# A two-layer graph network on one core: the output layer of pairs 0 to 12 added up in PSUM, with ScalarE writing the start value and copying the sum out

## The chip, the core and the metric

The kernel runs on one core of one Trainium2 chip. The core has five engines with a queue of their own each: TensorE (PE; its weight loads are shown apart as PEld), VectorE (DVE), ScalarE (ACT), GpSimd (POOL) and SyncE (SP, which here only issues transfers). Each works through its queue in the order in which the program was written, and they wait for one another on semaphores. The metric is the device time of one execution in microseconds, the median of several runs.

## The reference

32 graphs of 256 nodes with 128 features go through two layers, each followed by a residual and a layer norm. All is float32.

```
# layer 0 (x, adj):  conv branch, message branch, GRU gates
h      = relu(bn2(conv17(relu(bn1(conv1(x))))) + x)
A      = exp(-dist(s)) * adj;   msg = relu(x @ w_msg.T + b_msg);   x_nmp = A @ msg
r, z, n = gates of concat(h, x_nmp) and x
x      = layernorm(x + (1 - z) * n + z * x)

# layer 1 (x, adj)
h = (1 + eps) * x + adj @ x
h = relu(h @ W1 + b1)                 # 128 -> 256
x = layernorm(x + h @ W2 + b2)        # 256 -> 128: the output layer, the residual and the bias
```

The change is in the last line: the sum x + h @ W2 + b2.

## The kernel before

**Tiles.** Two graphs form a pair, so there are 16 pairs of 512 nodes; a tile of one pair is 128 partitions x 512 float32. PSUM is used as eight banks of 128 x 512, named CV, A1, DA, DB, GR, GNH, GNI and GZ.

**Loop.** The main loop runs over i = 0 to 14 in every engine's block; "block i" is one pass of it. Block i holds layer 0 of pair i, and layer 1 of pair i - 1 under the number n = i. The 17-tap convolution is done for two pairs (a "quad") at a time and is spread over two blocks, so even and odd blocks differ and two blocks make a period. Nothing is scheduled by a tool: the order of each queue is the order of the lines.

**Layer 1 of number n, by engine.** GpSimd's `half_means` and `scale_shift` (L611 to L617) finish the statistics of the first layer norm; ScalarE's `ln1_apply` (L869) writes the state `x1`; TensorE's `aggregate` (L1745) forms (1 + eps) x + adj x in bank A1; ScalarE's `agg_first` (L875) and VectorE's `agg_second` (L1272, semaphore `h_ready`) split it into a high and a low part; TensorE's `gin_hidden` and ScalarE's `gin_relu` (L885, L887) make the 256 hidden features; TensorE's `gin_out` (L1822) multiplies by W2 into A1 again (`gin_done`). Meanwhile GpSimd's `add_b2` (L622) puts x1 + b2 into `x1b` (`x1b_ready`). VectorE's `ln2_residual` (L1279) reads both and writes `y2` = A1 + x1b (`y2_ready`); in the next block VectorE takes the statistics of y2 (`ln2_tiles`, L1253), and the next `aggregate` may overwrite A1. Tiles x1b, y2 and the two output tiles lie in one SBUF tensor, `late`.

**When add_b2 runs.** GpSimd's loop holds `add_b2` back on purpose. In even blocks it waits for an early step of the convolution's transform on VectorE, in odd blocks for the last one:

```
if i % 2 == 0 and q + 1 < QUADS:
    pool.wait_ge(v_step, STEPS * (q + 1) + 2)
elif i % 2 == 1 and q + 1 < QUADS:
    pool.wait_ge(v_ready, 4 * (q + 1) + 3)
add_b2(i)
```

The second wait ends with the third `v_pair` of VectorE (L1093).

**The gates and the state.** TensorE's `conv_gates` ends the gate sums. ScalarE's `reset_gate` (L840) takes r out of bank GR; VectorE's `new_gate` (L1230, L1233) follows, then ScalarE's tanh of the new gate (L846), GpSimd's x - n (L666), and VectorE's `state_out` (L1238, L1240, semaphore `y_ready`), whose result TensorE turns in `turn_y` (L1785). After L846 ScalarE has `relu_msg` (L774, L780) and `seed_x` (L753), which copies x of a later pair into bank GZ, where TensorE's `last_tap` (L1653) adds the 17th tap of the convolution. That is the same idea as in the change: ScalarE writes a start value into a bank, and TensorE adds to it. `last_tap` stands right behind `turn_lr` (L1690) at the head of each block from 2 to 13. ScalarE's `copy_rows` (L789) at the head of a block feeds TensorE's `distances` (L1707).

## Time and profile before

| what | value |
| --- | --- |
| runs | 400.62 us median of 3 (400.19 to 401.86) |
| the profiled execution | 400.23 us, of which the span is 398.4 us |
| instructions | 7049 |
| TensorE busy | 380.7 us (96%) |
| VectorE busy | 354.8 us (89%) |
| ScalarE busy | 277.8 us (70%) |
| GpSimd busy | 193.9 us (49%) |
| mean granted clock of TensorE | 0.996 of full speed |

Times inside the span are counted from its start. A row gives a start and a length; an instruction's length goes on past the start of the next one on its engine, since its end is the end of its writes, so what an instruction takes up in its queue is the distance between two starts. A bracket at the end of a row is the idle time before it and what ended that. Between the profiled execution's own time and its span lie 1.8 us that no row shows.

### The profile page before, as it was taken

The numbers are of one execution on the slowest core, as the hardware profiler recorded it, in microseconds if no ns is written. First come the engines' busy times: TensorE is split into PE (matmuls) and PEld (weight loads), VectorE is DVE, ScalarE is ACT, GpSimd is POOL, SyncE is SP. The second block draws the span as 40 slices with busy tenths as digits, with TensorE's granted clock in tenths as the row PEclk, the third lists the DMA queues.
The fourth block names the chain that finished last, engine by engine and source line by source line (L and its number), as shares of the span: only waits on it lengthen the run. The fifth ranks groups of instructions, "written<-read, shape, count | busy, mean of one in ns | idle before, by whom it ended". The sixth has DMA issues, their size and how long they took to land.

```text
span 398.4 us, 7049 instructions
## 1 busy us (share of the span) xinstructions
PE 380.7 (96%) x2296; PEld 329.7 (83%) x2296; DVE 354.8 (89%) x744; ACT 277.8 (70%) x554; POOL 193.9 (49%) x364
## 2 busy tenths in 40 slices
PE   7999998999999999999999999999999999999984
PEld 6898887898888888888889888888889887878753
DVE  6889989899989998999989998999989997895885
ACT  2656465677877788777887788877887777757263
POOL 6372034382635627382645727282644726281624
PEclk9999999999999999999999999999999999999998
DMA  8922121120404021220403012303002020000001
GB/s 226 230 35 41 41 48 33 27 54 27 81 26 81 26 40 42 48 60 29 80 28 79 28 30 51 80 2 78 3 26 56 26 54 0 28 0 29 0 27 53
DMA packets 66442, 19.46 MB, mean 49 GB/s; under 512 B 59700, under 2 KB 66247, under 8 KB 66279
## 3 DMA queue, kind: packets, MB, share of 16 engines
q1 hardware_dynamic: 66110, 17.77, 19.2%
q10 hardware_dynamic: 168, 1.12, 0.8%
q0 software_dynamic: 128, 0.13, 0.5%
q8 instruction: 18, 0.29, 0.3%
q14 instruction: 18, 0.14, 0.1%
HBM read 14.82 MB, written 4.19 MB: 48 GB/s over the span
## 4 chain that ended last, share of the span: by engine, by line
DVE 45%; PE 32%; issue 10%; ACT 7%; POOL 3%; DMA 1%; SPq 1%; DVEq 0%; ACTq 0%
PE ps L1525 5%; PE ps L1745 5%; PE ps L1527 5%; PE ps L1526 5%; DVE yc L1155 5%; DVE st L1247 3%; DVE yT L1240 2%; DVE r_t L1238 2%; POOL rstd L615 2%; DVE g L1104 2%; DVE st L1253 2%; DVE r_t L1230 2%; DVE r_t L1233 2%; ACT x L869 2%; DVE amask_lo L1213 2%
## 5 line engine op out<-in xcount | busy, mean ns | idle before, releaser
L1525 PE MATMUL ps<-v_hi,w_hi 128*128 128x256 f32 x236 | 72.9, 309 | 1.5 <-DVE w_lo L1080 0.6
L1526 PE MATMUL ps<-v_lo,w_hi 128*128 128x256 f32 x236 | 67.3, 285 | 0.0
L1527 PE MATMUL ps<-v_hi,w_lo 128*128 128x256 f32 x236 | 67.2, 285 | 0.0
L666 POOL TENSOR_TENSOR r_t<-xT,r_t 128x512 f32<-128x512 f32 x15 | 19.2, 1281 | 92.4 <-ACT r_t L846 92.4
L1525 PEld LDWEIGHTS ps<-v_hi,w_hi 128*128 128x128 f32 x236 | 44.5, 188 | 4.1 <-DVE w_lo L1080 1.2
L1526 PEld LDWEIGHTS ps<-v_lo,w_hi 128*128 128x128 f32 x236 | 44.5, 188 | 1.2
L1527 PEld LDWEIGHTS ps<-v_hi,w_lo 128*128 128x128 f32 x236 | 44.6, 189 | 0.0
L622 POOL TENSOR_TENSOR late<-x,b_row 128x512 f32<-128x512 f32 x14 | 18.2, 1298 | 36.1 <-DVE v_t L1093 36.1
L628 POOL TENSOR_TENSOR adjT<-adjT,diag 128x512 f32<-128x512 f32 x16 | 20.8, 1300 | 28.5 <-DVE yT L1240 28.5
L1155 DVE SCALAR_TENSOR_TENSOR yc<-m_pm,ls,yc 128x512 f32<-128x512 f32 x48 | 34.6, 762 | 0.0
L1745 PE MATMUL ps<-adjT,x 128*128 128x256 f32 x128 | 31.1, 385 | 3.1 <-ACT x L869 1.6
L615 POOL TENSOR_TENSOR rstd<-var,minus_half 128x4 f32<-128x4 f32 x29 | 33.9, 1169 | 0.0
L1822 PE MATMUL ps<-gin,hidden 128*128 128x128 f32 x256 | 31.4, 275 | 0.4 <-ACT hidden L887 0.4
L1822 PEld LDWEIGHTS ps<-gin,hidden 128*128 128x128 f32 x256 | 30.0, 192 | 0.8 <-ACT hidden L887 0.6
L1745 PEld LDWEIGHTS ps<-adjT,x 128*128 128x128 f32 x128 | 23.1, 190 | 8.9 <-ACT x L869 4.2
L895 ACT ACTIVATE late<-late,shift,rstd 128x128 f32<-128x128 f32 x60 | 24.6, 483 | 2.2 <-POOL shift L617 2.2
L869 ACT ACTIVATE x<-ps,shift,rstd 128x128 f32<-128x128 f32 x56 | 21.1, 458 | 6.7 <-POOL shift L617 6.4
L814 ACT ACTIVATE v_hi<-v_t 128x552 fp32r<-128x552 f32 (+1 forms) x32 | 19.5, 610 | 8.5 <-DVE v_t L1093 8.3
L797 ACT ACTIVATE ps<-ps 128x1024 f32<-128x1024 f32 x16 | 16.1, 1009 | 12.3 <-PE ps L1707 12.3
L1127 DVE TENSOR_TENSOR v_lo<-v_t,v_hi 128x552 fp32r<-128x552 f32 (+1 forms) x32 | 21.1, 660 | 1.7 <-ACT v_hi L814 1.5
L1525 PE MATMUL ps<-x_hi,w_hi 128*128 128x512 f32 x48 | 20.4, 425 | 0.0
L1525 PE MATMUL ps<-xc_hi,w_hi 128*128 128x512 f32 x48 | 19.7, 410 | 0.6 <-DVE xc_lo L1168 0.6
(233 smaller groups left out, 1191.4 us busy)
## 6 DMA issues: line engine op xcount, KB each, us to landing
adj_sq<-in_adj_dram SPq DMA_DIRECT2D x64, 128.0 KB, 2.8
out_dram<-late SPq DMA_DIRECT2D x15, 256.0 KB, 2.1
x_in<-in_x_dram SPq DMA_DIRECT2D x48, 64.0 KB, 2.4
late<-in_L_gnn_conv_w_dram ACTq DMA_DIRECT2D x1, 1088.0 KB, 5.4
x_in<-in_x_dram SPq DMA_DIRECT2D x4, 256.0 KB, 5.7
ih_nat<-in_L_gnn_w_ih_dram SPq DMA_DIRECT2D x1, 384.0 KB, 4.0
gin<-in_L_gnn_W_dram SPq DMA_DIRECT2D x2, 128.0 KB, 3.5
out_dram<-late SPq DMA_DIRECT2D x2, 128.0 KB, 2.1
```

The costliest lines, as they stand in the source:

```text
L615: pool.tensor_tensor(rstd[:, slots], var[:, slots], minus_half[:, slots], ALU.pow).then_inc(ln_rstd, 1)
L628: pool.tensor_tensor(at, at, diag[:].unsqueeze(1).unsqueeze(1).to_broadcast([P, 2, BP, P]), ALU.add)\
L814: act.activation(v_hi[:, vs, :], v_t[:, vs, :], ACT.Copy).then_inc(v_hi_ready, 1)
L869: ins = act.activation(x1[:, t, :], ps[:, bank, t * P:(t + 1) * P], ACT.Identity, bias=shift[:, t:t + 1], scale=rstd[:, t:t + 1])
L895: ins = act.activation(out_tile(i)[:, t, :], y2[:, t, :], ACT.Identity, bias=shift[:, TILES + t:TILES + t + 1], scale=rstd[:, TILES + t:TI ...
L1127: dve.tensor_tensor(v_lo[:, vs, :], v_t[:, vs, :], v_hi[:, vs, :].bitcast(F32), ALU.subtract)\
L1155: ins = dve.scalar_tensor_tensor(sums(q, p1), pm, ls[:, p1, a:a + 1], sums(q, p1), ALU.mult, ALU.add)
L1525: pe.matmul(dst, w_hi[:, block_, :], moving_hi, start=start, stop=False)
L1526: pe.matmul(dst, w_hi[:, block_, :], moving_lo, start=False, stop=False)
L1527: return pe.matmul(dst, w_lo[:, block_, :], moving_hi, start=False, stop=stop)
L1745: ins = pe.matmul(ps[:, bank, k * N:(k + 1) * N].rearrange("c (p n) -> c p n", p=2), stationary[:, 2 * k + t, :], columns, start=(t == 0), ...
L1822: ins = pe.matmul(ps[:, bank, t * P:(t + 1) * P], hidden[:, h, t * P:(t + 1) * P], gin2[:, h, :], start=(h == 0 and not added), stop=(h == 1),
```

## The change

For n = 1 to 13 (`out_in_psum`), that is pairs 0 to 12, VectorE's `ln2_residual` goes. ScalarE gets two instructions. `seed_out(n)` waits for `x1b_ready` (GpSimd) and `h_ready` (VectorE has read A1 for the last time), and copies x1b into A1; `gin_out` of TensorE waits for it (`out_seeded`) and adds the product to what is there. `copy_y2(n)` waits for `gin_done` and copies A1 to y2. In even blocks `seed_out` stands ahead of `conv_first`, in odd blocks between `copy_minus` and `reset_gate`; `copy_y2` stands at the head of the next block, ahead of `copy_rows`. In `aggregate` only the first matmul into A1 carries the start flag. Pairs 13 to 15 are as before.

```diff
@@ -294,6 +294,7 @@
         msg_ready = sem("msg_ready")
         rows_ready = sem("rows_ready")
         msg_seeded = sem("msg_seeded")
+        out_seeded = sem("out_seeded")
         last_seeded = sem("last_seeded")
         amask_hi_ready = sem("amask_hi_ready")
         s_copied = sem("s_copied")
@@ -399,6 +400,10 @@
         def message(i):
             return i + 2 if i + 2 < PAIRS else None
 
+
+        def out_in_psum(n):
+            return 1 <= n <= PAIRS - 3
+
         def ln_slots(i):
             return BOTH_SLOTS if i >= 2 else LN1_SLOTS
 
@@ -764,6 +769,16 @@
                 act.wait_ge(hidden_ready, k - 2)
                 act.activation(msg_tiles, msg_row[:].unsqueeze(1).to_broadcast([P, TILES, SW]), ACT.Copy)\
                     .then_inc(msg_seeded, 1)
+
+            def seed_out(n):
+
+                act.wait_ge(x1b_ready, n)
+                act.wait_ge(h_ready, n)
+                act.activation(ps[:, A1, :].rearrange("c (t f) -> c t f", t=TILES), x1b, ACT.Copy).then_inc(out_seeded, 1)
+
+            def copy_y2(n):
+                act.wait_ge(gin_done, n)
+                act.activation(y2, ps[:, A1, :].rearrange("c (t f) -> c t f", t=TILES), ACT.Copy).then_inc(y2_ready, 1)
 
             def relu_msg(k):
                 if k < SEEDED:
@@ -941,6 +956,8 @@
             for i in range(PAIRS - 1):
                 q, even = i // 2, i % 2 == 0
                 ahead = q + 1 if not even and q + 1 < QUADS else None
+                if out_in_psum(i - 1):
+                    copy_y2(i - 1)
                 if i >= 1:
                     copy_rows(i)
                 if ahead is not None:
@@ -999,6 +1016,8 @@
                 if head(i) is not None and head(i) < DIRECT:
                     shift_x(head(i))
                 if even:
+                    if out_in_psum(i):
+                        seed_out(i)
                     conv_first(i)
                 if i >= 1:
                     gin_relu(i)
@@ -1008,6 +1027,8 @@
                     copy_rows(PAIRS - 1)
                 if ahead is not None:
                     copy_minus(ahead, 1)
+                if not even and out_in_psum(i):
+                    seed_out(i)
                 if i == 0:
                     act.wait_ge(setup_done, 1)
                 if i == 0:
@@ -1427,7 +1448,7 @@
                     turn_adj(1)
                 if i >= 1 and message(i) is not None and in_parts(message(i)):
                     message_second(message(i))
-                if i >= 1:
+                if i >= 1 and not out_in_psum(i):
                     ln2_residual(i)
 
 
@@ -1738,12 +1759,15 @@
                 for g, bank, done in ((GATE_R, GR, r_done), (GATE_N, GNI, n_done), (GATE_Z, GZ, z_done)):
                     gate_product(bank, FROM_CONV, g, xc_hi, xc_lo, False, True).then_inc(done, 1)
 
-            def batch_products(piece, bank, stationary, moving):
+            def batch_products(piece, bank, stationary, moving, clear_once=False):
+
                 for k in range(piece[0], piece[0] + piece[1]):
                     for t in range(2):
                         columns = moving[:, t, :].rearrange("m (p b n) -> m b p n", p=2, b=BP)[:, k]
                         ins = pe.matmul(ps[:, bank, k * N:(k + 1) * N].rearrange("c (p n) -> c p n", p=2),
-                                        stationary[:, 2 * k + t, :], columns, start=(t == 0), stop=(t == 1))
+                                        stationary[:, 2 * k + t, :], columns,
+                                        start=(t == 0 and not (clear_once and k > 0)), stop=(t == 1),
+                                        skip_group_check=clear_once)
                 return ins
 
             def neighbours(i):
@@ -1798,7 +1822,7 @@
                         pe.wait_ge(x_ready, NATURAL)
                     else:
                         pe.wait_ge(y2_ready, i)
-                batch_products(piece, bank, x1, adjT[i % 2]).then_inc(agg_done, 1)
+                batch_products(piece, bank, x1, adjT[i % 2], clear_once=out_in_psum(n)).then_inc(agg_done, 1)
 
             def gin_hidden(n, i):
                 pe.wait_ge(gin_split, 1)
@@ -1831,7 +1855,10 @@
                 if piece != WHOLE:
                     pe.wait_ge(tail_hidden_ready, n - PAIRS + 1)
                     pe.wait_ge(last_seeded, n - PAIRS + 1)
-                out_tiles(out_bank(piece), tile_range(piece), added=(piece != WHOLE)).then_inc(gin_done, 1)
+                if piece == WHOLE and out_in_psum(n):
+                    pe.wait_ge(out_seeded, n)
+                out_tiles(out_bank(piece), tile_range(piece), added=(piece != WHOLE or out_in_psum(n)))\
+                    .then_inc(gin_done, 1)
 
             pe.wait_ge(ident_ready, 1)
 
```

The queue of ScalarE at the end of odd block 5 and the head of block 6, before (L840 is `reset_gate`, L753 `seed_x`, L789 `copy_rows`):

```order
202 L765 ACTIVATE ps<-msg_row 128x4x132 [waits hidden_ready]
203 L820 ACTIVATE m_minus<-ps 128x256 [waits pm_ready,minus_done]
204 L840 ACTIVATE r_t<-ps,b_rs 128x512 [waits r_done]
205 L814 ACTIVATE v_hi<-v_t 128x552 [waits plus_done,v_ready]
206 L844 ACTIVATE z_t<-ps,b_zs 128x512 [waits z_done]
207 L846 ACTIVATE r_t<-r_t,cols 128x512 [waits w_ready]
208 L774 ACTIVATE msg_pre<-ps 128x4x3 [waits lr_built,msg_done]
209 L780 ACTIVATE msg_hi<-ps 128x512 [waits xn_done]
210 L753 ACTIVATE ps<-xT 128x512 [waits z_tanh,x_squared]
211 L789 ACTIVATE left<-ps 24x2x128 [waits dist_done,lr_turned]
```

The same place of the changed kernel, whose lines have other numbers (L855 is `reset_gate`, L777 `seed_out`, L781 `copy_y2`):

```order
210 L770 ACTIVATE ps<-msg_row 128x4x132 [waits hidden_ready]
211 L835 ACTIVATE m_minus<-ps 128x256 [waits pm_ready,minus_done]
212 L777 ACTIVATE ps<-late 128x512 [waits h_ready,x1b_ready]
213 L855 ACTIVATE r_t<-ps,b_rs 128x512 [waits r_done]
214 L829 ACTIVATE v_hi<-v_t 128x552 [waits plus_done,v_ready]
215 L859 ACTIVATE z_t<-ps,b_zs 128x512 [waits z_done]
216 L861 ACTIVATE r_t<-r_t,cols 128x512 [waits w_ready]
217 L789 ACTIVATE msg_pre<-ps 128x4x3 [waits lr_built,msg_done]
218 L795 ACTIVATE msg_hi<-ps 128x512 [waits xn_done]
219 L758 ACTIVATE ps<-xT 128x512 [waits z_tanh,x_squared]
220 L781 ACTIVATE late<-ps 128x512 [waits gin_done]
221 L804 ACTIVATE left<-ps 24x2x128 [waits dist_done,lr_turned]
```

One instruction has come in ahead of the reset gate, with two waits, and one ahead of `copy_rows`.

The queue of VectorE from the end of block 5 into block 6, before (L1219 is `message_second`, L1279 `ln2_residual`, L1238 and L1240 `state_out`):

```order
264 L1219 SCALAR_TENSOR_TENSOR msg_lo<-ps,msg_hi 128x512 [waits xn_done,msg_ready]
265 L1279 TENSOR_TENSOR late<-ps,late 128x512 [waits x1b_ready,gin_done]
266 L1238 SCALAR_TENSOR_TENSOR r_t<-z_t,r_t 128x512 [waits d_ready,z_tanh]
267 L1240 SCALAR_TENSOR_TENSOR yT<-xT,r_t 128x512 [waits e_ready]
268 L1253 BN_STATS st<-late 128x6 [waits y2_ready]
```

And in the changed kernel:

```order
260 L1240 SCALAR_TENSOR_TENSOR msg_lo<-ps,msg_hi 128x512 [waits xn_done,msg_ready]
261 L1259 SCALAR_TENSOR_TENSOR r_t<-z_t,r_t 128x512 [waits d_ready,z_tanh]
262 L1261 SCALAR_TENSOR_TENSOR yT<-xT,r_t 128x512 [waits e_ready]
263 L1274 BN_STATS st<-late 128x6 [waits y2_ready]
```

`state_out` now stands right behind `message_second`; nothing else has moved on VectorE, and on TensorE the order is the same, with one more wait ahead of each `gin_out`.

## Rows read from the trace of the kernel before

**Rows 1.** The page's busy time of each engine, its share and instructions.
```profile
PE 380.7 (96%) x2296; PEld 329.7 (83%) x2296; DVE 354.8 (89%) x744; ACT 277.8 (70%) x554; POOL 193.9 (49%) x364
```
**Rows 2.** Windows view, one period from 208.71 to 253.69 us: busy time by engine.
```profile
sum 44.98, PE 44.76 PEld 38.71 DVE 42.07 ACT 34.80 POOL 23.45; mean PE 22.38 PEld 19.35 DVE 21.03 ACT 17.40 POOL 11.72
```
**Rows 3.** The page's chain that ended last, shares of the span by engine.
```profile
DVE 45%; PE 32%; issue 10%; ACT 7%; POOL 3%; DMA 1%; SPq 1%; DVEq 0%; ACTq 0%
```
**Rows 4.** Groups by line and form: busy us, mean ns of one | idle before.
```profile
L1822 PE MATMUL ps<-gin,hidden 128*128 128x128 f32 x256 | 31.4, 275 | 0.4 <-ACT hidden L887 0.4
...
L1671 PE MATMUL ps<-msgse,xT 128*128 128x132 f32 x128 | 17.0, 276 | 0.0
...
L1279 DVE TENSOR_TENSOR late<-ps,late 128x512 f32<-128x512 f32 x15 | 10.2, 682 | 2.2 <-PE ps L1822 2.2
...
L753 ACT ACTIVATE ps<-xT 128x512 f32<-128x512 f32 x12 | 7.2, 602 | 0.0
```
**Rows 5.** Timeline, end of odd block 9: start us, length us, instruction [idle before].
```profile
251.62 0.44 DVE L1093 SCALAR_TENSOR_TENSOR v_t<-ev 128x276 f32<-128x276 f32 x1
...
252.14 1.30 POOL L622 TENSOR_TENSOR late<-x,b_row 128x512 f32<-128x512 f32 x1 [4.93 <-DVE v_t L1093]
...
252.97 0.69 ACT L840 ACTIVATE r_t<-ps,b_rs 128x512 f32<-128x512 f32 x1 [1.16 <-PE ps L1527]
```
**Rows 6.** Timeline, from block 9 into even block 10.
```profile
255.90 0.59 ACT L780 ACTIVATE msg_hi<-ps 128x512 fp32r<-128x512 f32 x1
256.38 0.60 ACT L753 ACTIVATE ps<-xT 128x512 f32<-128x512 f32 x1
...
256.01 1.28 POOL L666 TENSOR_TENSOR r_t<-xT,r_t 128x512 f32<-128x512 f32 x1 [2.57 <-ACT r_t L846]
...
256.74 0.25 PEld L1690 LDWEIGHTS ps<-ident,lr 128*128 128x128 f32 x2
257.05 0.30 PEld L1653 LDWEIGHTS ps<-hs,hh_nat 128*128 128x128 f32 x2
...
257.13 0.68 DVE L1279 TENSOR_TENSOR late<-ps,late 128x512 f32<-128x512 f32 x1
257.73 0.68 DVE L1238 SCALAR_TENSOR_TENSOR r_t<-z_t,r_t 128x512 f32<-128x512 f32 x1
...
258.96 0.28 PE L1527 MATMUL ps<-v_hi,w_lo 128*128 128x256 f32 x1
259.19 0.66 PE L1785 MATMUL ps<-ident,yT 128*128 128x128 f32 x4
```
**Rows 7.** Timeline, end of odd block 1.
```profile
70.86 1.30 POOL L622 TENSOR_TENSOR late<-x,b_row 128x512 f32<-128x512 f32 x1 [6.20 <-DVE v_t L1093]
...
71.97 0.69 ACT L840 ACTIVATE r_t<-ps,b_rs 128x512 f32<-128x512 f32 x1 [1.16 <-PE ps L1527]
```
**Rows 8.** Timeline, from block 13 into block 14.
```profile
345.94 1.27 POOL L666 TENSOR_TENSOR r_t<-xT,r_t 128x512 f32<-128x512 f32 x1 [2.58 <-ACT r_t L846]
...
347.59 0.68 DVE L1238 SCALAR_TENSOR_TENSOR r_t<-z_t,r_t 128x512 f32<-128x512 f32 x1
...
349.05 0.66 PE L1785 MATMUL ps<-ident,yT 128*128 128x128 f32 x4 [0.41 <-DVE yT L1240]
```
**Rows 9.** Timeline, from even block 8 into odd block 9.
```profile
234.25 1.28 POOL L666 TENSOR_TENSOR r_t<-xT,r_t 128x512 f32<-128x512 f32 x1 [7.83 <-ACT r_t L846]
...
235.97 0.68 DVE L1238 SCALAR_TENSOR_TENSOR r_t<-z_t,r_t 128x512 f32<-128x512 f32 x1
...
236.21 0.77 ACT L789 ACTIVATE right<-ps 24x256 fp32r<-24x256 f32 x2
...
237.43 0.42 PEld L1785 LDWEIGHTS ps<-ident,yT 128*128 128x128 f32 x4 [0.17 <-DVE yT L1240]
238.01 0.53 PEld L1707 LDWEIGHTS ps<-right,left 24*128 24x128 f32 x4 [0.17 <-issue]
```
**Rows 10.** Timeline, ScalarE in even block 8, behind `ln2_apply`.
```profile
228.40 0.63 ACT L827 ACTIVATE xc_hi<-yc 128x512 fp32r<-128x512 f32 x1 [1.70 <-DVE yc L1163]
```

## The prediction

> **What bounds the kernel now.** I read the busy times first. TensorE is busy 380.7 of 398.4 us, VectorE 354.8, ScalarE 277.8 [rows 1]. VectorE looks loaded and ScalarE looks free, which is the invitation to this change. The chain that ended last seems to say the same: 45% of it lies on VectorE, 32% on TensorE [rows 3]. The windows view of one period of two blocks corrects that: in 44.98 us TensorE is busy 44.76, so it stands idle for 0.22 us, while VectorE has 2.9 us free and ScalarE 10.2 [rows 2]. Two engines are tied: VectorE's results come just in time for a TensorE that hardly waits. Time can then only be won by the few tenths of a microsecond that TensorE waits, and is lost by anything that comes late for it. So the question is not how much work leaves VectorE but what reaches TensorE earlier, and what later.
>
> Two places where TensorE is served just in time matter here. At the head of a block it wants the start value that ScalarE's L753 writes: in block 10 that copy ends at 256.38 + 0.60 = 256.98, and `last_tap` L1653 loads at 257.05, directly behind the L1690 load that ended at 256.99 [rows 6]. There is no slack at all. Twelve matmuls later it wants y: the last L1527 starts at 258.96, and L1785 at 259.19, where the matmuls before stood 0.12 apart, so some 0.11 us are waited for y [rows 6]. The same wait into an odd block reads 0.17 us at the weight load [rows 9].
>
> **What leaves VectorE.** Thirteen of fifteen L1279, 682 ns each [rows 4]; in the queue one takes up 0.60 us, from its start at 257.13 to that of L1238 at 257.73 [rows 6]. That is 13 x 0.60 = 7.8 us of VectorE. What does it bring to TensorE? L1238, the next in the queue, also waits for GpSimd's L666. Into an even block L666 ends at 256.01 + 1.28 = 257.29 [rows 6], into an odd one at 234.25 + 1.28 = 235.53, where L1238 starts at 235.97 [rows 9]. So y comes at most 0.4 us earlier, not 0.60, and TensorE only waited 0.1 to 0.17 for it: before that it has its convolution matmuls to do. The layer-norm statistics that follow read what TensorE turned, so they too come only that much earlier. I take 0.12 us for each of the six passages from an even into an odd block (n = 2 to 12): 0.7 us gained.
>
> The Trainium skill, page "Perfetto Trace Analysis", section "Optimizing Scalar/DVE Operations", says that where VectorE is saturated, moving work to ScalarE may pay. The period's 2.9 us of free VectorE and 0.22 us of idle TensorE speak against it here; what it would give is the second rival.
>
> **What comes to TensorE and ScalarE, where hidden.** The output matmuls add to a bank that ScalarE has filled. The nearest rows are L1671, which does just that with 276 ns each, and L1822 with 275 [rows 4]: no cost. `copy_y2` and `seed_out` are copies of 128x512 like L753, 602 ns [rows 4]. In the queue L753 started 0.48 us behind the L780 before it [rows 6], so I take 0.52 between 0.48 and 0.60. `seed_out` of even blocks meets 1.70 us in which ScalarE waits for VectorE ahead of L827 [rows 10]: no cost. `copy_y2` pushes back `copy_rows`, whose last copy ended at 236.21 + 0.77 = 236.98 and which TensorE first needs at 238.01 [rows 9]: 1.0 us of cover for 0.5 us. If that cover were gone, it would be up to 0.5 us a block.
>
> **The new wait.** In an odd block `seed_out` stands ahead of the reset gate and waits for `x1b`. GpSimd makes it late there, since it waits for VectorE's third pair of transforms: L1093 ends at 252.06, L622 runs from 252.14 to 253.44 [rows 5]. ScalarE, idle since 251.81, until now takes up the reset gate L840 at 252.97, the moment TensorE has it ready [rows 5]. Now it stands at `seed_out` until 253.44, and everything behind that in its queue stands too. With 0.06 us for the hop (L1093 to L622 took 0.08) and 0.52 for the copy, L840 starts at 254.02: **1.05 us late**. Behind it come VectorE's L1230 and L1233, then ScalarE's L846, which waits for L1233, then L780 and L753 at 255.90 and 256.38 [rows 6]. From 252.97 on these are 3.4 us of dependent steps, each taken up within 0.1 to 0.2 us of the one before, so the start value for `last_tap` is 1.05 us late as well. TensorE has enough to do until L1690 and then waits: about 1.00 us. `gin_out` itself is not held up, since the bank is seeded at about 254.1, and its matmuls begin near 255.1.
>
> How much is kept? y moves less than 1.05: L666 ends at 258.34, L1238 starts near 258.4 instead of 257.73, so y is 0.7 late, and TensorE, 1.0 late, no longer waits the 0.11 for it. That leaves 0.89 us a passage. The work behind it goes by TensorE's turned y and matmuls, which are all late by the same, so nothing gives it back.
>
> The pattern repeats in all seven odd blocks 1 to 13. In block 1 L622 ends at 72.16, which makes L840 start at 72.74 instead of 71.97 [rows 7]: 0.75 us. Blocks 3, 5, 7, 9 and 11 are as block 9: 5 x 0.89 = 4.45 us. Behind block 13 there is no start value to write, but TensorE already waits 0.41 us for y; L666 would end at 347.21 + 1.05 = 348.26, L1238 start at 348.31 instead of 347.59 [rows 8]: 0.72 us.
>
> **Sum.** 0.75 + 4.45 + 0.72 = 5.9 us lost, 0.7 us gained: 5.2 us slower. Against the profiled execution's own 400.23 us this makes 405.4; that execution lies 0.4 under the median of the runs, 400.62, so on the scale of the medians it is **405.8 us**. The unknown prices move it a little: 0.48 us for the copy and no hop give 0.10 less in each of seven blocks (-0.7), 0.60 us for the copy and 0.08 for the hop 0.10 more (+0.7).
>
> **Rivals.**
> 1. *The wait costs nothing, only the gain is left.* This needs x1b a full 1.05 us sooner against the reset gate, for instance because VectorE, relieved of 0.6 us, reaches its third pair earlier. Then about 0.12 us in each of twelve passages is won: 1.3 to 1.5 us, 399.2 us. Against it: in odd blocks VectorE's way to L1093 goes by TensorE's sums, and the overlap of L622 and L840 reads alike in all seven blocks, though their VectorE loads differ. Chance 0.05.
> 2. *VectorE alone is the bound* and all of its 7.8 us come off: 392.8 us. The 45% of the chain speak for it, the 0.22 us of idle TensorE in a period against it. Chance 0.03.
> 3. *TensorE makes up for it.* If the wait at L1653 is only partly kept (another 0.5 us of slack in the row from the reset gate to L753, or waits of TensorE later in the block that vanish), each odd block costs 0.3 us instead of 0.9: about 1.5 us slower, 402.1 us. Chance 0.07.
> 4. *ScalarE's queue is filled.* Into even blocks `copy_y2` comes on top of the 1.05 us: `copy_rows` then ends near 260.0, and `distances` wants it near 260.7. If the copies or their hops take 0.7 us more, TensorE waits again, some 0.5 us in each of seven blocks: 409.3 us. Chance 0.10.
>
> The forecast keeps 0.75. A measurement of this kernel can tell about 0.5%, 2 us, from no change. Slower by more than that are the forecast, rival 4 and a part of rival 3: 0.87. Within it lie rival 1 and the rest of rival 3: 0.09. Faster: rival 2 and a little: 0.04. The range reaches from 403.2, between rival 3 and the forecast, to 408.4, below rival 4.
>
> **What would show it.** In the changed profile: L840's successor (`reset_gate`) in odd blocks with no idle time of its own and `seed_out` with 1.6 us of idle time ahead of it, ended by GpSimd's `add_b2`, seven times; the even ones ended by nothing. TensorE idle for about 0.9 us ahead of `last_tap` in blocks 2, 4 to 12, and 1.1 us ahead of `turn_y` in block 14. The period 45.8 us instead of 45.0; VectorE busy 8.9 us less in all, ScalarE 15.7 us more. The prediction is wrong if the period is shorter than 45.0, if `seed_out` finds x1b ready, or if TensorE's new wait stands elsewhere, ahead of `distances` or `gin_out`.

## The result and the profile after

The changed kernel takes 407.04 us (median of 4 runs, 404.89 to 408.08), the kernel before 401.15 (4 runs, 400.19 to 401.86): a ratio of 1.0144, 95% interval 1.0118 to 1.017. The same file, run again beside others, took 405.45 us (5 runs, 405.06 to 406.70) against 401.03: 1.0121, interval 1.01 to 1.0143. Slower, by 4.4 to 5.9 us. The profiled execution took 404.89 us with a span of 403.1 at a mean granted clock of 0.998, 4.7 us more than the span of 398.4 before.

The page's busy times, which answer to [rows 1], and its chain by engine, which answers to [rows 3]:

```profile
PE 379.4 (94%) x2296; PEld 329.4 (82%) x2296; DVE 347.6 (86%) x731; ACT 289.0 (72%) x580; POOL 193.1 (48%) x364
...
PE 68%; DVE 15%; issue 5%; ACT 5%; POOL 4%; DMA 1%; DVEq 0%; SPq 0%; POOLq 0%; ACTq 0%
```

VectorE lost 7.2 us of work and ScalarE took up 11.2. TensorE has as much to do as before and takes longer over it, so it now waits. The chain has moved from VectorE to TensorE, which says only that of two tied engines the other is now followed first: it has become slower all the same.

The windows view of one period, here from block 7's reset gate to block 9's, answers to [rows 2]:

```profile
sum 45.65, PE 44.53 PEld 38.65 DVE 41.12 ACT 36.58 POOL 23.44; mean PE 44.53 PEld 38.65 DVE 41.12 ACT 36.58 POOL 23.44
```

45.65 us in place of 44.98, and TensorE idle for 1.12 in place of 0.22. The waits view (engine, tile and line of the waiting instruction, what ended the wait, us in total, times, longest) names where:

```profile
ACT ps L777 <- POOL late L627: 11.3, 7, 1.7
...
PE ps L1674 <- issue: 4.9, 6, 0.9
```

L777 is `seed_out`, held seven times by GpSimd's `add_b2` (L627), once for each odd block. L1674 is `last_tap`, with 4.9 us in six places. The profile names no releaser for that wait ("issue"); `last_tap` waits for three semaphores, the start value's among them. The timeline from block 9 into block 10 shows what is done just ahead of it (start us, length us, instruction, idle time before it), and answers to [rows 5, 6]:

```profile
253.81 0.44 DVE L1114 SCALAR_TENSOR_TENSOR v_t<-ev 128x276 f32<-128x276 f32 x1
...
254.33 1.30 POOL L627 TENSOR_TENSOR late<-x,b_row 128x512 f32<-128x512 f32 x1 [4.92 <-DVE v_t L1114]
...
255.67 0.60 ACT L777 ACTIVATE ps<-late 128x512 f32<-128x512 f32 x1 [1.67 <-POOL late L627]
...
256.21 0.67 ACT L855 ACTIVATE r_t<-ps,b_rs 128x512 f32<-128x512 f32 x1
...
256.91 0.69 DVE L1251 SCALAR_TENSOR_TENSOR r_t<-r_t,ghn 128x512 f32<-128x512 f32 x1 [1.51 <-ACT r_t L855]
...
259.60 0.60 ACT L758 ACTIVATE ps<-xT 128x512 f32<-128x512 f32 x1
260.12 0.60 ACT L781 ACTIVATE late<-ps 128x512 f32<-128x512 f32 x1
...
260.30 0.69 PE L1674 MATMUL ps<-hs,hh_nat 128*128 128x256 f32 x2 [0.87 <-issue]
...
262.30 0.60 PE L1809 MATMUL ps<-ident,yT 128*128 128x128 f32 x4
```

Read it from above. `add_b2` ends at 255.63 and `seed_out` starts 0.04 later. The reset gate L855 comes behind it at 256.21 with no idle time of its own, and VectorE, which before had waited 0.48 us for it, waits 1.51. The start value (L758) ends at 260.20, and TensorE, idle for 0.87 us, takes up `last_tap` at 260.30. `copy_y2` (L781) stands behind the start value and delays nothing that TensorE wants here. The turn of y (L1809) has no idle time any more. Behind block 13 there is no start value to wait for; TensorE there waits for y, 1.16 us where it was 0.41 [rows 8]:

```profile
353.72 0.66 PE L1809 MATMUL ps<-ident,yT 128*128 128x128 f32 x4 [1.16 <-DVE yT L1261]
```

One measure serves all experiments below: the step from the start of one block's reset gate on ScalarE to the next one's, since it leaves out start-up and tail. The median over the blocks in the middle, from block 2 to block 12, is given for the five steps from an even into an odd block and the five from an odd into an even one:

| kernel | block 0 to 1 | even to odd | odd to even | block 13 to 14 | gate 0 to gate 14 |
|---|---|---|---|---|---|
| before | 21.02 | 21.81 | 23.17 | 22.51 | 314.46 |
| changed | 21.77 | 22.67 | 22.98 | 22.24 | 318.97 |

The first reset gate starts at 50.95 us before and 51.10 after, and from the gate of block 14 to the end it is 33.0 in both. So the 4.7 us of the span are the 4.5 of the loop and 0.15 of start-up.

One step of the changed kernel stands out that the medians leave out. From block 11 to 12 it takes 23.33 us, where the other four from an odd into an even block take 22.94 to 22.98; before it was 23.17 there, as in most of the others. In block 12 VectorE stands idle between two of its own operations, which it does not in block 10 (VectorE's L1176 and L1184 in blocks 10 and 12):

```profile
274.42 1.40 DVE L1176 SCALAR_TENSOR_TENSOR yc<-m_pm,ls,yc 128x512 f32<-128x512 f32 x2
275.92 0.49 DVE L1184 SCALAR_TENSOR_TENSOR yc<-ps,bn_scale,yc 128x256 f32<-128x256 f32 x1
...
320.09 1.40 DVE L1176 SCALAR_TENSOR_TENSOR yc<-m_pm,ls,yc 128x512 f32<-128x512 f32 x2
321.94 0.48 DVE L1184 SCALAR_TENSOR_TENSOR yc<-ps,bn_scale,yc 128x256 f32<-128x256 f32 x1 [0.46 <-DVE yc L1176]
```

The same 0.45 us stand at this place, and cost some 0.35 us, in all seven profiles of kernels with thirteen pairs changed, and in none of the other five (0.10 to 0.11 us there). So it comes with the change, and its cause is open.

### The profile page after: what moved, and what is told of

Read it like the earlier page. It is cut to its first block, busy times and chain, and to the rows that moved or that the text cites. A ratio compares the mean times of both kernels' runs of the same rounds, so it can differ in the third digit from the quotient of the medians.

```text
span 403.1 us, 7062 instructions
## 1 busy us (share of the span) xinstructions
PE 379.4 (94%) x2296; PEld 329.4 (82%) x2296; DVE 347.6 (86%) x731; ACT 289.0 (72%) x580; POOL 193.1 (48%) x364
## 3 DMA queue, kind: packets, MB, share of 16 engines
q10 hardware_dynamic: 168, 1.12, 0.8%
## 4 chain that ended last, share of the span: by engine, by line
PE 68%; DVE 15%; issue 5%; ACT 5%; POOL 4%; DMA 1%; DVEq 0%; SPq 0%; POOLq 0%; ACTq 0%
PE ps L1546 12%; PE ps L1548 11%; PE ps L1547 11%; PE ps L1767 7%; PE ps L1846 6%; PE ps L1692 3%; PE ps L1674 3%; POOL rstd L620 2%; PE ps L1809 2%; DVE st L1268 2%; ACT x L884 2%; PE ps L1800 2%; DVE yc L1176 2%; DMA conv_nat<-in_L_gnn_conv_w_dram 1%; PE ps L1802 1%
## 5 line engine op out<-in xcount | busy, mean ns | idle before, releaser
L627 POOL TENSOR_TENSOR late<-x,b_row 128x512 f32<-128x512 f32 x14 | 18.2, 1297 | 36.0 <-DVE v_t L1114 36.0
L1176 DVE SCALAR_TENSOR_TENSOR yc<-m_pm,ls,yc 128x512 f32<-128x512 f32 x48 | 33.7, 743 | 0.0
L1251 DVE SCALAR_TENSOR_TENSOR r_t<-r_t,ghn 128x512 f32<-128x512 f32 x15 | 10.3, 689 | 13.3 <-ACT r_t L855 13.3
L1674 PE MATMUL ps<-hs,hh_nat 128*128 128x256 f32 x48 | 16.9, 433 | 4.9 <-issue 4.9
```

The lines of the kernel that those rows point to most:

```text
L1176: ins = dve.scalar_tensor_tensor(sums(q, p1), pm, ls[:, p1, a:a + 1], sums(q, p1), ALU.mult, ALU.add)
L1674: return pe.matmul(ps[:, GZ, b * N:(b + 1) * N].rearrange("c (p m) -> c p m", p=2), tap, hs[:, at:at + N].rearrange("c (m p) -> c p m", p= ...
```

## The experiments

The theory was: the loss is `seed_out`'s wait for x1b in odd blocks, ahead of the reset gate, and the relief of VectorE is worth only a few tenths of a microsecond a block. Against it stood that VectorE alone is the bound, that ScalarE's queue is too full (`copy_y2`), and that the start value, held up by an awkward order, is the only thing late. Ratios are to the kernel before, run on the same chip.

| run | median (range, runs), us | before, us | ratio (95% interval) |
|---|---|---|---|
| change in even blocks only | 399.52 (398.81 to 400.04, 5) | 400.71 | 0.9973 (0.9956 to 0.9989) |
| x1b made earlier | 399.39 (399.12 to 400.86, 10) | 400.71 | 0.9974 (0.9963 to 0.9985) |
| odd `seed_out` behind the reset gate | 398.58 (398.16 to 399.04, 4) | 400.71 | 0.9949 (0.9934 to 0.9964) |
| before, with the wait alone | 405.11 (404.50 to 405.60, 4) | 400.71 | 1.0111 (1.0095 to 1.0126) |
| before, residual sums left out | 398.60 (398.20 to 399.59, 5) | 401.03 | 0.9948 (0.9930 to 0.9966) |
| before, x1b made earlier | 401.25 (400.67 to 402.14, 10) | 401.03 | 1.0011 (0.9998 to 1.0023) |
| the change again | 405.45 (405.06 to 406.70, 5) | 401.03 | 1.0121 (1.0100 to 1.0143) |
| y2 copied twice | 406.16 (405.56 to 406.31, 4) | 401.48 | 1.0103 (1.0073 to 1.0133) |
| start value ahead of the message | 407.04 (406.30 to 409.79, 4) | 401.48 | 1.0141 (1.0106 to 1.0176) |
| `seed_out` behind the gate, again | 398.55 (398.33 to 399.78, 6) | 401.48 | 0.9924 (0.9902 to 0.9947) |

The steps of the same runs, from their profiled executions:

| run | block 0 to 1 | even to odd | odd to even | block 13 to 14 | gate 0 to gate 14 |
|---|---|---|---|---|---|
| change in even blocks only | 21.02 | 21.65 | 23.17 | 22.52 | 312.99 |
| x1b made earlier | 21.93 | 21.65 | 23.00 | 22.24 | 313.15 |
| odd `seed_out` behind the reset gate | 21.03 | 21.65 | 22.99 | 22.24 | 312.21 |
| before, with the wait alone | 21.24 | 22.31 | 23.16 | 22.27 | 317.80 |
| before, residual sums left out | 21.01 | 21.65 | 22.99 | 22.20 | 312.28 |
| before, x1b made earlier | 21.91 | 21.78 | 23.16 | 22.50 | 314.88 |
| y2 copied twice | 21.81 | 22.68 | 23.00 | 22.25 | 319.65 |
| start value ahead of the message | 21.80 | 22.78 | 23.07 | 22.30 | 319.91 |
| the change again | 21.77 | 22.69 | 22.98 | 23.13 | 320.83 |
| `seed_out` behind the gate, again | 21.00 | 21.65 | 23.01 | 22.31 | 312.72 |

**The change in even blocks only.**

```diff
         def out_in_psum(n):
-            return 1 <= n <= PAIRS - 3
+            return 2 <= n <= PAIRS - 3 and n % 2 == 0
...
                 if piece == WHOLE and out_in_psum(n):
-                    pe.wait_ge(out_seeded, n)
+                    pe.wait_ge(out_seeded, n // 2)
```

> The changed kernel with only the even numbers n = 2 to 12 in PSUM; odd n go back to VectorE. Theory 'new wait' (the loss comes only from the seed that stands ahead of the reset gate in odd blocks and waits for x1b): no such wait is left, six passages win about 0.16 us each, so 1.0 us faster than the kernel before, about 400.1 us, idle of TensorE ahead of last_tap gone. Theory 'filled queue' (the added ScalarE instructions themselves cost, wherever they stand): six of thirteen pairs still pay 0.4 us each, about 403.5 us. Theory 'VectorE is the bound': 6 x 0.60 us less, about 397.5 us.

399.52 us, 0.6 below what I expected, and the step from even to odd is 21.65 where the kernel before has 21.81. With the odd blocks as before, the change wins 0.16 us for each pair that it treats. By the steps all of the loss lies with the odd ones, apart from the 0.35 us of block 12, which this kernel does not have.

**Two ways to take the odd wait away.** The first lets GpSimd add the bias before VectorE's third pair of transforms is done, by leaving out what holds it back:

```diff
                     if i % 2 == 0 and q + 1 < QUADS:
                         pool.wait_ge(v_step, STEPS * (q + 1) + 2)
-                    elif i % 2 == 1 and q + 1 < QUADS:
-                        pool.wait_ge(v_ready, 4 * (q + 1) + 3)
                     add_b2(i)
```

> The changed kernel, but GpSimd's add_b2 of odd blocks no longer waits for VectorE's third pair of transforms, so x1b is ready about 5 us sooner; both ScalarE instructions stay where they are. 'New wait': the seed finds x1b ready and fits into ScalarE's 1.16 us of idle time ahead of the reset gate; thirteen small gains are left, about 1.5 to 2 us faster than before, 399.2 us. 'Filled queue': as slow as the change or nearly, 405 us or more. A third outcome: GpSimd's early sum (1.3 us) delays something of GpSimd or VectorE in odd blocks, then 0.1 to 0.5 us a period are lost again, 400 to 403 us.

The second leaves GpSimd as it is and puts the odd `seed_out` behind the reset gate and the first transform in ScalarE's queue:

```diff
                 if ahead is not None:
                     copy_minus(ahead, 1)
-                if not even and out_in_psum(i):
-                    seed_out(i)
...
                 if ahead is not None:
                     v_first(ahead, 2)
+                if not even and out_in_psum(i):
+                    seed_out(i)
                 update_gate(i)
```

> The changed kernel with the seed of odd blocks moved behind the reset gate, ahead of the update gate; x1b is as late as before. 'New wait': the reset gate starts when TensorE has it, as in the kernel before; the seed delays the update gate's tanh by about 0.3 us, which nobody waits for yet; about 1.5 us faster than before, 399.6 us. 'Filled queue': as many instructions in the queue between reset gate and start value, so as slow as the change, 406 us.

Both are faster than before, 399.39 us (0.2 above the expected value) and 398.58 us (1.0 below it). With the whole change and no wait, the steps are 21.65 and 22.99: the relief is worth 0.16 us a step into odd blocks and 0.18 into even ones. The timeline of the second, ScalarE in odd block 9, shows where the new copy finds its place:

```profile
250.90 1.30 POOL L627 TENSOR_TENSOR late<-x,b_row 128x512 f32<-128x512 f32 x1 [4.93 <-DVE v_t L1114]
...
251.73 0.69 ACT L855 ACTIVATE r_t<-ps,b_rs 128x512 f32<-128x512 f32 x1 [1.15 <-PE ps L1548]
252.32 0.66 ACT L829 ACTIVATE v_hi<-v_t 128x552 fp32r<-128x552 f32 x1
...
252.87 0.59 ACT L777 ACTIVATE ps<-late 128x512 f32<-128x512 f32 x1
...
253.39 0.68 ACT L859 ACTIVATE z_t<-ps,b_zs 128x512 f32<-128x512 f32 x1
253.97 0.72 ACT L861 ACTIVATE r_t<-r_t,cols 128x512 f32<-128x512 f32 x1
```

The reset gate is taken up 1.15 us after ScalarE came free, as before (1.16 in [rows 5]). x1b is there at 252.20, and `seed_out` at 252.87 waits for nothing. The copy is hidden because VectorE works on the reset gate's result meanwhile. In the first variant the reset gate has 0.66 us of idle time left where it had 1.16: the copy goes into that gap, which shows the gap is large enough for the copy and not for the wait and the copy. That variant pays once, in block 1 (21.93 against 21.02), of which more below.

**The wait without the change.** On the kernel before, ScalarE gets the wait for x1b and nothing else:

```diff
                 if ahead is not None:
                     copy_minus(ahead, 1)
+                if not even and i <= PAIRS - 3:
+                    act.wait_ge(x1b_ready, i)
```

> The kernel before, with nothing moved to PSUM, but ScalarE waits for x1b ahead of the reset gate in the odd blocks 1 to 13. It tells the wait's share of the loss from that of the copy behind it. 'New wait': the reset gate starts 0.53 us late instead of 1.05 us (0.25 us in block 1), and TensorE loses what is over its slack and its wait for y, about 0.4 us in each of seven blocks: 2.5 us slower than before, 403.6 us. 'Filled queue': no instruction is added, so no loss, 401 us.

405.11 us, more than expected. Its waits and its timeline in block 9 and 10:

```profile
ACT r_t L840 <- POOL late L622: 11.3, 7, 1.7
```

```profile
256.50 0.69 ACT L840 ACTIVATE r_t<-ps,b_rs 128x512 f32<-128x512 f32 x1 [1.64 <-POOL late L622]
...
260.61 0.69 PE L1655 MATMUL ps<-hs,hh_nat 128*128 128x256 f32 x2 [0.32 <-issue]
...
262.72 0.42 PEld L1787 LDWEIGHTS ps<-ident,yT 128*128 128x128 f32 x4 [0.17 <-DVE yT L1242]
```

The step into odd blocks grows by 0.50 us (22.31 against 21.81) and the step out of them does not shrink (23.16). I had taken it that TensorE, later by the wait, would no longer wait its 0.11 us for y. It still does, 0.17 us at the weight load: with the residual sum still on VectorE, y is late by as much as everything else. This prices the parts: from 21.65 without the wait to 22.67 in the change are 1.02 us; 0.50 are the wait alone, which leaves 0.52 for the copy that stands between the wait and the reset gate. What the loop lost here, 3.34 us, is 3.20 in the steps into the seven odd blocks, less 0.24 from block 13 to 14, and 0.4 of longer steps: two here, from block 7 to 8 and 9 to 10, against one in the profile of before, of the kind that the last section comes to. The rest of the distance in this profile is start-up: the first reset gate starts at 52.30 us, 1.35 later than before, and the wait does not stand there. The two profiles show what does (start-up before, then with the wait alone; the windows view ends with granted clock, DMA share and GB/s):

```profile
8.72 0.66 PE L1619 MATMUL ps<-ident,x_in 128*128 128x128 f32 x4 [0.64 <-DMA x_in<-in_x_dram]
12.00:14.00 2.00, 2.00 (x14) 1.81 (x14) 1.08 (x2) 1.73 (x6) 0.00 (x0) 1.00 0.98 232
...
9.36 0.66 PE L1621 MATMUL ps<-ident,x_in 128*128 128x128 f32 x4 [1.35 <-DMA x_in<-in_x_dram]
12.00:14.00 2.00, 2.00 (x9) 1.63 (x7) 0.00 (x0) 0.95 (x3) 0.00 (x0) 0.50 0.70 156
```

The transfer of x lets TensorE begin 0.64 us later. Then, from 10 to 16 us, the granted clock is 0.78, 0.50 and 0.86 in three windows of 2 us, that is at the lower of its two levels (1.2 and 2.4 GHz) for some of the time, where it was 1.00 before; a matmul of 128x512 takes 0.63 us in place of 0.39 to 0.40. Behind that, ScalarE is some 1.35 us late and stays so. TensorE had stood idle for 1.35 us shortly before, and for 0.72 us at about the time at which the clock fell, against 0.64 and 0.59 in the other profile. That this is why it fell is not shown.

**VectorE's relief by itself.** The kernel before without twelve of its fifteen residual sums, so nobody adds state and bias for those pairs and the output is not the network's. Those who read y2 wait for the matmuls instead (waits not shown here).

```diff
-                if i >= 1:
+                if i == 1 or i == PAIRS - 2:
                     ln2_residual(i)
```

> The kernel before with the residual sum of n = 2 to 13 left out altogether: nobody adds state and bias, the second layer norm of pairs 1 to 12 works on an old y2. VectorE loses twelve of its sums, ScalarE gets nothing. It shows what the relief of VectorE alone can bring. 'Tied' (TensorE has hardly any idle time): 0.16 to 0.18 us for each of twelve passages, 2.0 us, 398.6 us. 'VectorE is the bound': 12 x 0.60 = 7.2 us, 393.4 us.

398.60 us. If VectorE alone were the bound, twelve times 0.60 us would have come off. What came off is 2.2 us of the loop (314.46 to 312.28), and the steps read 21.65 and 22.99, the same as with the whole change and `seed_out` behind the gate. So 0.60 us less on VectorE brings 0.16 to 0.18, whoever does the work instead, and ScalarE's two copies cost nothing where they do not wait, apart from the 0.35 us of block 12, which the kernel without the sums does not have (22.98 there). The Trainium skill, page "Perfetto Trace Analysis", section "Optimizing Scalar/DVE Operations", says that offloading to ScalarE may make sense if VectorE is saturated; by these steps it does, at under a third of the time that leaves VectorE.

**Is ScalarE's queue filled?** `copy_y2` done twice in the changed kernel, the first time into a tile that nobody reads then:

```diff
             def copy_y2(n):
                 act.wait_ge(gin_done, n)
+                act.activation(ghn[:], ps[:, A1, :], ACT.Copy)
                 act.activation(y2, ps[:, A1, :].rearrange("c (t f) -> c t f", t=TILES), ACT.Copy).then_inc(y2_ready, 1)
```

> The changed kernel with the bank copied out twice at the head of blocks 2 to 14: once into the tile ghn, which nobody reads at that time, then into y2. It tests whether copy_y2 is hidden. 'New wait': the second copy (0.5 us) still fits ahead of the row copies that the distances want (1.0 us of cover into odd blocks, 0.7 us into even ones), so as the change, at most 0.1 us a block more, 405.5 to 407 us; the odd-to-even step of the reset gate stays 22.98 us. 'Filled queue': another 0.5 us in each of thirteen blocks, 411 us or more.

406.16 us, 1.0103: no more than the change itself, and the steps are the same to 0.04 us. The copy was hidden. Its cover nearly ends there, though:

```profile
261.04 0.60 ACT L781 ACTIVATE ghn<-ps 128x512 f32<-128x512 f32 x1
...
261.52 0.61 ACT L782 ACTIVATE late<-ps 128x512 f32<-128x512 f32 x1
...
262.75 0.77 ACT L805 ACTIVATE right<-ps 24x256 fp32r<-24x256 f32 x2
...
263.75 0.53 PEld L1729 LDWEIGHTS ps<-right,left 24*128 24x128 f32 x4 [0.17 <-ACT right L805]
```

The profile now names `copy_rows` as what ended the idle time ahead of the weight load for `distances`. That idle time is no price of the copy: it is 0.17 us before the change too [rows 9], and the load starts 6.62 us behind the reset gate of block 9 with one copy as with two. But `copy_rows` ends at 263.52, 0.23 us ahead of the load, and into odd block 9 the distance is 0.11 us (241.03 and 241.14). A third copy, at 0.48 us between starts, would by this estimate be paid for; no run here has one.

**Start value ahead of the message.** In the changed kernel TensorE's wait shows at `last_tap`, for the start value. Giving that to TensorE earlier is the edit that the waits view invites:

```diff
                 update_gate(i)
-                if message(i) is not None:
-                    relu_msg(message(i))
                 if i + 1 < PAIRS and direct(i + 1) is not None:
                     seed_x(direct(i + 1))
+                if message(i) is not None:
+                    relu_msg(message(i))
```

> The changed kernel with ScalarE's seed_x (the start value that last_tap adds to) moved ahead of the message's relu, so that it comes 0.54 us sooner behind the late reset gate. It tells what is late next. If the delay reaches TensorE by the start value alone, TensorE's idle time of 0.87 us ahead of last_tap falls to 0.35 us and about 0.5 us comes back in each of six even blocks: 402.5 us. My sum says that y is 0.7 us late by its own way: the idle time falls ahead of last_tap and comes back ahead of turn_y, since y, another 0.1 us later for the later relu, is ready at about the time at which the changed kernel turns it: 405.5 to 406.5 us, no gain.

407.04 us, no gain at all, as forecast, though 0.5 us above the upper end expected:

```profile
260.70 0.69 PE L1674 MATMUL ps<-hs,hh_nat 128*128 128x256 f32 x2 [0.30 <-issue]
...
263.29 0.66 PE L1809 MATMUL ps<-ident,yT 128*128 128x128 f32 x4 [0.43 <-DVE yT L1261]
```

The wait ahead of `last_tap` falls from 0.87 to 0.30 us, and 0.43 us return ahead of the turn of y. Since the reset gate is late, its whole chain is late, and the start value is only the first of its products that TensorE asks for. The steps are even 0.1 longer than the change's (22.78 and 23.07). The message now comes later to VectorE, which waits 0.60 us for it ahead of the sums that make y, and the turn of y takes 0.66 us here, against 0.60 in the change, where TensorE did not wait for it.

**x1b earlier, in the kernel before.** The same edit of GpSimd as in the second run, to see what it does alone:

> The kernel before, nothing moved, but GpSimd's add_b2 of odd blocks no longer waits for VectorE's third pair of transforms. If the early sum costs nothing by itself, 400.7 us, and the gain of the changed kernel with early x1b comes from the relief alone. If GpSimd's earlier sum disturbs VectorE or the row build of the next pair, 401 to 402 us, and that would be why the early version gained a little less than the one with the seed behind the reset gate.

401.25 us against 401.03: nothing that can be told from zero in the median, but the step into block 1 takes 21.91 us instead of 21.02, and the others are as before to 0.03. So what the early x1b costs in block 1 has nothing to do with the change. It goes with an overlap with VectorE (last section).

**The two that were repeated.**

> The changed kernel once more, beside the others on one chip. Its loop, from the reset gate of block 0 to that of block 14, should again take about 4.5 us more than before, since the loop repeats to a hundredth of a microsecond from period to period; its time by the median 405.5 to 406.5 us. What varies is the start-up ahead of block 0 and single steps of VectorE that take 0.4 us longer.

> The version with the seed of odd blocks behind the reset gate once more, against the kernel before in five rounds: 2.1 us faster, ratio 0.995, its loop from reset gate 0 to reset gate 14 312.2 us against 314.5.

The first is the change without an edit, the second has the edit shown above. The change came out at 1.0121, within its first interval. Its loop did not come out as expected: 320.83 us, 6.4 more than before and not 4.5. The steps into blocks 10 and 12 are each 0.4 us longer than in the first profile (see the last section), and the step from block 13 to 14 takes 23.13 us in place of 22.24. There the granted clock differs, in this profile and in the first one:

```profile
356.00:359.00 3.00, 3.00 (x14) 2.90 (x15) 2.93 (x12) 1.45 (x3) 2.06 (x4) 0.55 0.01 3
...
356.00:359.00 3.00, 3.00 (x21) 2.74 (x21) 2.97 (x6) 1.98 (x7) 2.84 (x6) 1.00 0.01 3
```

It was at the lower of its two levels for most of these 3 us, a matmul of 128x256 took 0.41 us in place of 0.28, and by the end of the twelve matmuls of the convolution that follow the distances TensorE was 0.85 us late. TensorE had waited 1.17 us for y shortly before; in the first profile it had waited 1.16 there and the clock stayed, so why it fell is open.

The kernel with `seed_out` behind the gate, on another chip, came out at 398.55 us against 401.48, 0.9924 (0.9902 to 0.9947), a little better than the expected 0.995; its loop took 312.72 us where 312.2 was expected. It is the best of all: 2 to 3 us faster than the kernel before and some 7 to 9 faster than the change, with one instruction moved past two others in ScalarE's queue. Its busy row, in the first of its two runs, has the same work as the changed kernel's:

```profile
PE 378.6 (95%) x2296; PEld 329.5 (83%) x2296; DVE 347.7 (88%) x731; ACT 289.0 (73%) x580; POOL 192.7 (49%) x364
```

## Why the prediction held, and where it did not

**TensorE and VectorE tied, few tenths to be won.** Right in kind. VectorE's 7.8 us were not worth 7.8, as the runs with no wait and the run without the sums show. **The gain is the term of the sum that was mis-sized.** I took 0.12 us for each of six passages into odd blocks, and 0.11 of TensorE's wait that would vanish in the others. The steps show 0.16 and 0.18, and in both kinds: 0.34 us for a pair of blocks where my terms made 0.23. Part of the reason can be read from the passage into block 10. From the start of `last_tap` to the turn of y it was 2.11 us before (257.08 to 259.19) and is 2.00 after (260.30 to 262.30). That is the wait for y, gone. Most of the rest lies in the turn of y itself, L1785 and L1809, whose row reads 0.66 us before and 0.60 after. Nor did the 0.11 behave as reasoned: the run with the wait alone keeps it. It goes because the sum has left VectorE, not because TensorE is later.

**The new wait in odd blocks.** Right in place, mechanism and size. Forecast: the reset gate 1.05 us late, made of the wait for `add_b2` and the copy; `seed_out` with 1.6 us of idle time, seven times; measured 1.67 in block 9, seven times, and 1.02 us between the steps with and without the wait, 0.50 for the wait and 0.52 for the copy. TensorE idle some 0.9 us ahead of `last_tap` six times: 0.58 in block 2, 0.85 to 0.87 in the other five. Block 1: forecast 0.75 (the prediction's own two starts, 72.74 and 71.97, make 0.77), measured 21.77 less 21.02, 0.75. Block 14: forecast 1.1 us ahead of the turn of y, measured 1.16.

**What comes to ScalarE is hidden.** Right, by the doubled copy and by the equal steps of the run without the sums. Of the 1.0 us of cover for `copy_rows` that I read from [rows 9], the doubled copy leaves 0.11 into an odd block. **The busy times were forecast too high**: 8.9 us less for VectorE and 15.7 more for ScalarE, from the lengths of single instructions. The page's figure has 7.2 and 11.2, since instructions of one engine overlap by their ends and the page counts that stretch once. 26 copies by the 0.43 us that this makes of each are less than the 0.48 to 0.54 between starts in a full queue, and nothing of the time hangs on it.

**The sum.** 5.2 us forecast. For one pair of blocks it was 0.89 less 0.12, that is 0.77; measured 45.65 less 44.98, 0.67. The loop as a whole lost 4.5 us, and two things in that are not of the sum: the profile of before has one step that is 0.4 us longer for another reason (last section), which makes the loss look smaller, and the change has the 0.35 us of block 12, which no term of mine foresaw. Without both, 4.6 us are left for the terms. The medians of the two sets of runs put the loss at 5.9 and 4.4. The forecast of 405.8 lies between 405.45 and 407.04, and that it lies so near to both is in part luck: the four runs behind 407.04 differ by 3.2 us among themselves, those of before by 1.7, and the profiled execution, from which the steps are read, is the fastest of the four and the one with the highest granted clock (0.998, the others 0.990 to 0.995).

**The rivals.** That the wait costs nothing falls with the seven waits at L777. One argument against it was misread: the overlap of L622 and L840 is not alike in all seven blocks, it is 0.19 us in block 1 [rows 7] and 0.47 in block 9 [rows 5], as the sum itself has it. That VectorE alone is the bound falls with 398.60 us for the kernel without the sums. That ScalarE's queue is filled falls with the doubled copy. That TensorE makes up for most of it falls with the step of 22.67: nothing of the 1.02 is given back later in the block, apart from the relief that the change brings anyway. The run with the start value first shows why: take the first late product away, and the next is late.

## What to carry to other kernels

An instruction moved to an idle engine brings its waits into a queue that works in order, and everything behind it waits too. So before moving it, look up when the last of its producers is done (here GpSimd's x1b, done 0.47 us after the reset gate was due), and compare that with what stands next in the new queue. Here two places later turned 5 us lost into 2 us won, with the same work on every engine. And when two engines are tied, price the relief by how long the bound engine waits for the relieved one, not by the work that leaves.

## What was not expected of the hardware

**An operation of VectorE took over twice as long beside one of GpSimd.** In the kernel before with x1b early, GpSimd's `add_b2` falls beside VectorE's L1125, both with two inputs in SBUF:

```profile
65.34 1.27 POOL L622 TENSOR_TENSOR late<-x,b_row 128x512 f32<-128x512 f32 x1
...
65.55 1.65 DVE L1125 TENSOR_TENSOR v_lo<-v_t,v_hi 128x552 fp32r<-128x552 f32 x1 [0.73 <-ACT v_hi L812]
...
67.25 0.39 PE L1523 MATMUL ps<-v_hi,w_hi 128*128 128x256 f32 x1 [1.42 <-DVE v_lo L1125]
```

In the kernel as it was, the same operation runs without that neighbour:

```profile
64.84 0.73 DVE L1127 TENSOR_TENSOR v_lo<-v_t,v_hi 128x552 fp32r<-128x552 f32 x1 [0.73 <-ACT v_hi L814]
...
65.63 0.39 PE L1525 MATMUL ps<-v_hi,w_hi 128*128 128x256 f32 x1 [0.51 <-DVE v_lo L1127]
```

0.73 us became 1.65, and TensorE's wait grew from 0.51 to 1.42: the 0.9 us that block 1 loses in both runs with x1b early. GpSimd's own operation kept its length (1.27 us), and VectorE's ends 0.59 us behind its end. The wait that holds x1b back avoids this in block 1; in the other odd blocks nothing is lost without it, by the steps. The Trainium skill, page "GPSIMD Engine Reference", section "Specifications", says that GpSimd's SBUF interfaces are shared with VectorE and that instructions of VectorE with two SBUF inputs contend with it; this trace agrees, and puts 0.9 us on it for this pair.

**Single steps 0.4 us longer.** In six of the twelve kept profiles one or two of the steps into blocks 4 to 12 are longer by about 0.4 us, in blocks that change from one profile to the next. (The 0.35 us of block 12 in the result's section are another matter: no overlap stands there.) In the kernel before, blocks 6 and 8:

```profile
180.29 1.29 POOL L622 TENSOR_TENSOR late<-x,b_row 128x512 f32<-128x512 f32 x1
...
180.91 1.88 DVE L1155 SCALAR_TENSOR_TENSOR yc<-m_pm,ls,yc 128x512 f32<-128x512 f32 x2
...
225.12 1.30 POOL L622 TENSOR_TENSOR late<-x,b_row 128x512 f32<-128x512 f32 x1
...
226.38 1.40 DVE L1155 SCALAR_TENSOR_TENSOR yc<-m_pm,ls,yc 128x512 f32<-128x512 f32 x2
```

The pair of operations takes 1.88 us where it overlaps `add_b2` and 1.40 where it starts as that ends. The changed kernel's second profile has it too, in block 12:

```profile
319.85 1.29 POOL L627 TENSOR_TENSOR late<-x,b_row 128x512 f32<-128x512 f32 x1
...
320.48 1.88 DVE L1176 SCALAR_TENSOR_TENSOR yc<-m_pm,ls,yc 128x512 f32<-128x512 f32 x2
```

All eight such steps in the six profiles have this overlap. So tenths of a microsecond in the order of two engines decide whether 0.4 us are lost in these blocks; in block 2 the overlap costs nothing that the steps show (23.87 us with it before, 23.85 without it in the change). This, the start-up (first reset gate between 50.95 and 52.30 us over these profiles) and the granted clock are what I see behind the spread between executions of one kernel. Of the 16 executions of the kernel before that stand beside the kernel without the sums, the five with a mean granted clock of 0.993 took 401.05 to 401.81 us, the four at 0.998 or 0.999 took 399.92 to 400.84. No run here tested the overlap by moving `add_b2` in even blocks; it rests on these rows.
